# The tail of a mixture-of-experts kernel: last block's order, half copies and final sums rearranged

## The edit

- In the first of the two remaining blocks the transposes of the last block's hidden layer (`turn_hidden`) come after all eight output matmuls, not in their midst, and ScalarE stores before it computes the last GELU.
- The two half outputs go to banks 7 and 6 in place of 4 and 5, VectorE copies them in place of ScalarE, after the gathered sums of tiles 0 to 2. The bias products of all four tiles come before them, and the final products have another order.
- Each token tile has one semaphore for both gathers. VectorE adds a tile's two gathered rows back to back; all four closes come after the last sum.
- GpSimd adds the residual of tiles 0 and 1 (before: 0 to 2), VectorE of tiles 2 and 3 (before: 3). Output stores are issued in the order 0, 2, 1, 3.

```diff
-        HALF = (pb[4][:, 0:D // 2], pb[5][:, 0:D // 2])
+        HALF = (pb[7][:, 0:D // 2], pb[6][:, 0:D // 2])
...
-            for n in range(NT):
+            for n in (0, 2, 1, 3):
                 sp.wait_ge(final_ready[n], 1)
                 sp.dma_start(out[tile(n), :], got[:, n, 0, :]).then_inc(out_stored, 16)
...
+            store_y(2 * last, 0)
             gelu(2 * last + 1, 1, 16 * last + 16)
-            store_y(2 * last, 0)
-            act.wait_ge(y_free[1], 16 * last + 16)
-            for c in range(2):
-                act.wait_ge(half_psum, c + 1)
-                nc.scalar.activation(ysb[:, 1, c * D // 2:(c + 1) * D // 2], HALF[c], ACT.Copy).then_inc(half_taken, 1)
...
-                        .then_inc(y_gathered[n][c], 16)
-            for n in range(NT - 1):
+                        .then_inc(y_gathered[n], 16)
+            for n in range(NT // 2):
                 pool.wait_ge(clipped, n + 1)
                 nc.gpsimd.tensor_tensor(got[:, n, 0, :], got[:, n, 0, :], x_res[:, n, :], ALU.add) \
                     .then_inc(final_ready[n], 1)
...
-            def add_gathered(n, c):
-                dve.wait_ge(y_gathered[n][c], 16)
-                link(nc.vector.scalar_tensor_tensor(cn[:, n, :], got[:, n, c, :], wgot[:, c, n:n + 1],
-                                                    cn[:, n, :], ALU.mult, ALU.add))
-
-            def close(n):
+            def add_gathered(n):
+                dve.wait_ge(y_gathered[n], 32)
+                for c in range(2):
+                    link(nc.vector.scalar_tensor_tensor(cn[:, n, :], got[:, n, c, :], wgot[:, c, n:n + 1],
+                                                        cn[:, n, :], ALU.mult, ALU.add))
+
+            for n in range(NT - 1):
+                add_gathered(n)
+            for c in range(2):
+                dve.wait_ge(half_psum, c + 1)
+                if c == 0:
+                    dve.wait_ge(y_free[1], 16 * last + 16)
+                nc.vector.tensor_copy(ysb[:, 1, c * D // 2:(c + 1) * D // 2], HALF[c]).then_inc(half_taken, 1)
+            add_gathered(NT - 1)
+            for n in range(NT):
                 y = got[:, n, 0, :]
                 dve.wait_ge(last_psum, n + 1)
                 link(nc.vector.tensor_tensor(y, pb[n][:, :], cn[:, n, :], ALU.add))
                 nc.vector.tensor_scalar(y, y, CLIP, -CLIP, ALU.min, ALU.max).then_inc(clipped, 1)
-
-            for n in range(NT):
-                add_gathered(n, 0)
-                if n >= 2:
-                    close(n - 2)
-                if n == NT - 1:
-                    close(n - 1)
-                add_gathered(n, 1)
-            close(NT - 1)
-            dve.wait_ge(clipped, NT)
-            y = got[:, NT - 1, 0, :]
-            nc.vector.tensor_tensor(y, y, x_res[:, NT - 1, :], ALU.add).then_inc(final_ready[NT - 1], 1)
+                if n >= NT // 2:
+                    dve.wait_ge(clipped, n + 1)
+                    nc.vector.tensor_tensor(y, y, x_res[:, n, :], ALU.add).then_inc(final_ready[n], 1)
...
-            output(2 * last, 0, 16 * last + 16, lambda: turn_hidden(2 * last + 1))
+            output(2 * last, 0, 16 * last + 16)
+            turn_hidden(2 * last + 1)
 
             pe.wait_ge(last_ready, 1)
             for n in range(NT):
                 ins = nc.tensor.transpose(XT[:, tile(n)], last_w[:, n, :], ident[:, :])
             ins.then_inc(lastT_psum, 1)
+            for n in range(NT):
+                mm(pb[n][:, :], wselT[:, n, :], b2_sb[:, :], start=True, stop=False, skip_group_check=True)
+
             pe.wait_ge(gelu_done, 2 * last + 2)
             pe.wait_ge(w2_in[1], 16 * last + 16)
+            pe.wait_ge(y_taken, 2 * last + 2)
+            pe.wait_ge(last_taken, 1)
             for c in range(2):
                 for f in range(FT):
                     at = f * D + c * D // 2
                     ins = mm(HALF[c], hT[:, 1, f, :], w2[:, 1, at:at + D // 2], start=(f == 0), stop=(f == FT - 1))
                 ins.then_inc(half_psum, 1)
 
-            for n in range(NT):
-                if n % 2 == 0:
-                    for i in (n, n + 1):
-                        mm(pb[i][:, :], wselT[:, i, :], b2_sb[:, :], start=True, stop=False, skip_group_check=True)
-                for c in range(2):
-                    if n == 0:
-                        pe.wait_ge(half_taken, c + 1)
-                        pe.wait_ge(last_taken, 1)
-                    half = slice(c * D // 2, (c + 1) * D // 2)
-                    ins = mm(pb[n][:, half], last_wT[:, n, :], ysb[:, 1, half], start=False, stop=True,
-                             skip_group_check=True)
-                ins.then_inc(last_psum, 1)
+            for n, c in ((0, 0), (1, 0), (0, 1), (1, 1), (2, 0), (2, 1), (3, 0), (3, 1)):
+                pe.wait_ge(half_taken, c + 1)
+                half = slice(c * D // 2, (c + 1) * D // 2)
+                ins = mm(pb[n][:, half], last_wT[:, n, :], ysb[:, 1, half], start=False, stop=True,
+                         skip_group_check=True)
+                if c:
+                    ins.then_inc(last_psum, 1)
```

More of the change, by code:

```diff
@@ L271, in perceiver_kernel @@
         y_free = [sem(f"y_free{u}") for u in range(2)]
-        y_gathered = [[sem(f"y_gathered{n}_{c}") for c in range(2)] for n in range(NT)]
+        y_gathered = [sem(f"y_gathered{n}") for n in range(NT)]
         half_psum, half_taken = sem("half_psum"), sem("half_taken")
@@ L1776, in turn_hidden, with output @@
                 ins.then_inc(hT_psum, 1)
-            def output(b, u, loaded, between=None):
+            def output(b, u, loaded):
                 pe.wait_ge(gelu_done, b + 1)
@@ L1783, in output @@
                 for f in range(FT):
-                    if between and f == 3:
-                        between()
                     ins = mm(YP[:, :], hT[:, u, f, :], w2[:, u, f * D:(f + 1) * D], start=(f == 0), stop=(f == FT - 1))
```

## What the kernel has to compute

```python
def ffn(h, gate_w, w1, b1, w2, b2):
    x = h.reshape(Bb * Ss, Dd)                       # 512 x 512
    probs = softmax(x @ gate_w.T)
    top2_p, top2_i = top_k(probs, 2)
    w = top2_p / maximum(top2_p.sum(-1, keepdims=True), 1e-10)
    hh = gelu(einsum('nd,edf->nef', x, w1) + b1)     # E = 14, F = 1024
    all_out = einsum('nef,efd->ned', hh, w2) + b2
    moe_out = w[:, 0:1] * all_out[n, top2_i[:, 0]] + w[:, 1:2] * all_out[n, top2_i[:, 1]]
    return clip(x + moe_out, -100.0, 100.0)
x = x + ffn(layernorm(x), ...)
```

## Where the time went without the edit

| what | us |
|---|---|
| median of three runs (lowest, highest) | 483.13 (482.81, 484.28) |
| profiled execution, its own time | 483.13 |
| its span in the trace | 481.4 |
| TensorE busy (share of the span) | 446.3 (93%) |
| VectorE busy | 279.1 (58%) |
| ScalarE busy | 163.1 (34%) |
| GpSimd busy | 52.1 (11%) |
| issue of the eight gathers, first and last start | 460.02, 469.52 |
| last matmuls of the halves into PSUM, start and length of the stretch | 456.32, 7.07 |

### Profiler output for the unedited kernel

One profiled execution on the slowest core, in us unless ns is written; L12 is line 12 of the kernel. 1 busy time (PEld: TensorE's weight loads), 2 busy tenths in 40 slices (PEclk: granted clock), 3 DMA queues, 4 the chain that ended last, 5 costly groups with the idle time before them and its releaser, 6 DMA issues.

```text
span 481.4 us, 8059 instructions
## 1 busy us (share of the span) xinstructions
PE 446.3 (93%) x3103; PEld 325.5 (68%) x3112; DVE 279.1 (58%) x552; ACT 163.1 (34%) x316; POOL 52.1 (11%) x59
## 2 busy tenths in 40 slices
PE   2797999999999999997999898999999999999991
PEld 1464665689898999995867766666666666666660
DVE  5639477874263233158567895556665555566527
ACT  4153135133331132143235353423344444333300
POOL 1300000001311110112030410000000000000064
PEclk9989899999999999999899999999999999999997
DMA  8997499003999739000434277989999999984544
GB/s 272 400 338 263 146 403 324 2 0 139 407 406 406 305 88 372 3 1 1 178 125 157 117 260 237 306 327 367 371 348 335 327 344 336 350 327 175 173 140 144
DMA packets 52382, 116.95 MB, mean 243 GB/s; under 512 B 4834, under 2 KB 4850, under 8 KB 52352
## 3 DMA queue, kind: packets, MB, share of 16 engines
q1 hardware_dynamic: 25984, 67.12, 37.1%
q10 hardware_dynamic: 24800, 44.62, 26.4%
q0 software_dynamic: 1568, 4.79, 3.1%
HBM read 93.98 MB, written 21.50 MB: 240 GB/s over the span
## 4 chain that ended last, share of the span: by engine, by line
PE 80%; DVE 11%; DMA 4%; issue 2%; POOL 1%; ACT 1%; SPq 0%; DVEq 0%; ACTq 0%; POOLq 0%
PE banks L1786 17%; PE banks L1551 8%; PE banks L1763 5%; PE banks L1765 5%; PE banks L1764 5%; PE banks L1615 4%; PE banks L1456 3%; PE banks L1417 3%; PE banks L1385 3%; PE banks L1419 3%; PE banks L1418 3%; DMA A<-in_ctxT 3%; PE banks L1404 2%; PE banks L1633 2%; PE banks L1775 2%
## 5 line engine op out<-in xcount | busy, mean ns | idle before, releaser
L1786 PE MATMUL banks<-w,A 128*128 128x512 f32 x208 | 91.6, 592 | 0.0
L670 ACT ACTIVATE A<-banks,b_sb 128x128 f32<-128x128 f32 x112 | 30.5, 383 | 111.9 <-issue 60.4
L1786 PEld LDWEIGHTS banks<-w,A 128*128 128x128 f32 x208 | 38.5, 190 | 43.1 <-issue 43.0
L1289 DVE COPY A<-banks 128x512 f32<-128x512 f32 x28 | 18.0, 686 | 68.0 <-PE banks L1765 67.8
L1217 DVE TENSOR_TENSOR w_lo<-w,w_hi 128x1024 fp32r<-128x1024 f32 x48 | 55.4, 1216 | 0.0
L1551 PE MATMUL banks<-A,w 128*128 128x128 f32 x384 | 48.1, 283 | 0.0
L603 ACT ACTIVATE w_hi<-w 128x1024 fp32r<-128x1024 f32 x48 | 47.3, 1094 | 0.8 <-ACT A L670 0.8
L1551 PEld LDWEIGHTS banks<-A,w 128*128 128x128 f32 x384 | 45.7, 198 | 0.7
L1763 PE MATMUL banks<-w_hi,xr 128*128 128x512 f32 x100 | 40.1, 401 | 1.5 <-DVE xr L1234 1.5
L1764 PE MATMUL banks<-w_lo,xr 128*128 128x512 f32 x104 | 40.5, 389 | 0.0
L1765 PE MATMUL banks<-w_hi,xr 128*128 128x512 f32 x100 | 39.0, 390 | 0.0
(11 more groups left out here) (288 smaller groups left out, 761.2 us busy)
## 6 DMA issues: line engine op xcount, KB each, us to landing
w<-in_w SPq DMA_DIRECT2D x12, 2048.0 KB, 10.1
w<-in_w ACTq DMA_DIRECT2D x12, 2048.0 KB, 11.2
rows_dram<-att ACTq DMA_DIRECT2D x1, 14592.0 KB, 42.7
A<-in_ctxT SPq DMA_DIRECT2D x8, 1024.0 KB, 10.5
A<-in_ctx SPq DMA_DIRECT2D x8, 1024.0 KB, 8.6
w<-in_w SPq DMA_DIRECT2D x6, 1024.0 KB, 5.8
rows_dram<-A ACTq DMA_DIRECT2D x13, 256.0 KB, 3.2
w<-in_wlT SPq DMA_DIRECT2D x3, 1024.0 KB, 15.2
```

Source lines behind the costliest of these rows:

```text
L670: ins = nc.scalar.activation(hT[:, u, f, :], HT[f // 4][:, tile(f % 4)], ACT.Gelu, bias=b1_sb[:, u, f:f + 1])
L1786: ins = mm(YP[:, :], hT[:, u, f, :], w2[:, u, f * D:(f + 1) * D], start=(f == 0), stop=(f == FT - 1))
```

## A guess before measuring

A chain was taken to set the end: first output's store, GpSimd's eight gathers, VectorE's work until the last store. The last residual add moves from 478.93 to near 480.9, 2.0 us more, giving 485.1 us, range 484.0 to 486.2.

## Timing with the edit

Slower: a run takes 0.59% more time than it did.

The changed kernel took 486.77 us (median of 20 runs) against 483.99 us for the kernel before beside it: ratio 1.0059, 95% interval 1.0041 to 1.0078, that is 2.9 us more (2.0 to 3.8). One of the 20 runs took 1576.52 us and counts as slow; the ratio leaves it out, and the median without it is 486.65. The range of 484.0 to 486.2 did not hold it, though the direction was right. Its profiled execution took 490.43 us with a span of 488.6, so 3.7 us above its own median; it has to be read in two pieces.

The account below looks back on a forecast made before the run.

Parts of the forecast that it names:

- the early store: Last block's first output: eight transposes, 0.88 us, leave the matmul stored, so the store and all gathers come 0.9 us earlier.
- The other outcome that I named: GpSimd's gathers 1.5 to 2 us earlier, VectorE's operations short: 482.6 us, not slower; chances faster 0.05, within 0.3% 0.30.
- the last block's GELU: ScalarE, behind the whole output matmul: starts about 3 us later, but the final matmuls wait for VectorE anyway.
- The row behind the last landing: VectorE after the eighth gather: tile 3's add pair, four closes, two residual adds, about 7.6 us with gaps.
- two overlaps with GpSimd: GpSimd's two residual additions beside VectorE's row stretch its operations, adding 0.5 to 1.0 us.
- The last products: TensorE's last eight matmuls, after about 6 us waiting for copied halves, may be slow and hold a close some 0.4 us.
- The base and the size of the increase: Whole kernel: base 483.13 us plus 2.0 us, the last residual add ending near 480.9 where it ended at 478.93.
- a residual addition moved to VectorE: VectorE's row at the end: each of its two residual adds takes 0.69 us behind the eighth landing.

## Afterwards

### Why the range missed though the mechanism held

Here the tail is the time from VectorE's first copy of the last hidden layer, which both kernels reach alike, to the end. A sum is VectorE's weighted addition of gathered rows to `cn`, a close its addition of a PSUM bank with the clip behind it.

**The cause of the slowdown.** The change is 2 to 3 us slower because VectorE sums and closes the token tiles too late. Before, one close and seven of the eight sums were done or begun at 471.91, and from 473.36 on, about when the eighth gather was in (issued at 469.52, and the others took some 3.6 us), 5.6 us were left. Now the last pair of sums, four closes and two residual additions stand in one row of 8.5 us behind the eighth gather's landing, after VectorE had been idle 1.3, 1.2 and 0.4 us ahead of pairs of sums. With VectorE's, GpSimd's and the store queue's part (and the copies) put back as before, and TensorE's new order and the early store kept, the kernel took 484.36 us against 483.97 (ratio 1.0012, 0.9992 to 1.0032): the loss was gone. Of that part, the copies put back on ScalarE alone gave nothing (486.39 against 483.97, ratio 1.0049), nor did tile 2's residual on GpSimd with the stores in tile order (487.46 against 484.40, ratio 1.0049), which leaves the order of the sums and closes, with the wait for both gathers of a tile. With the copies on ScalarE, two closes moved ahead of the last sums took the tail from 35.2 to 34.0 us, in one profile each; the times, 486.39 and 485.87 us, can't be told apart.

**The early store: right.** I had the first block's store and all gathers come 0.9 us earlier, since eight transposes left its way. They did, 7.8 us into the tail in place of 8.7. VectorE's row starts with the eighth landing, so in the changed kernel this should count in full, though no run put the store alone back. The other outcome that I named, gathers 1.5 to 2 us earlier since fewer sums disturb them, did not come: from first to last issue GpSimd took 9.45 us where it took 9.50. Under the old order of sums the early store bought nothing: the half products began 3.7 us later and ended 5.5 us later, and the first close, which waited 1.59 us for TensorE, came 0.5 us later than before. I had the last block's GELU start about 3 us later and cost nothing, as the last matmuls wait for VectorE anyway. It started 3.6 us later, and in both profiles of the changed kernel TensorE did wait for VectorE's copies.

**The row behind the last landing: right.** I had the last pair of sums, four closes and two residual additions at 7.6 us, since they no longer overlap with the landings (I counted two closes as hidden before; only the first was). 7.6 us plus 0.5 to 1.0 for two overlaps with GpSimd was the sum. It measured 8.5, of which two clips of 0.99 in place of 0.43 are 1.1 us; without them it is 7.4, so 0.2 too much in the row and 0.1 too little in the overlaps nearly cancelled. The Trainium skill, "SBUF — State Buffer", section "SBUF: two separate sides", says that GpSimd and a VectorE operation in a two-port mode, or one with two SBUF inputs, share one pair of ports, which the instruction that starts first holds to its end. The trace agrees in the order of things: the clip that began at 482.67 ended at 483.66, just behind GpSimd's addition of 482.12 to 483.38. Counted from the same point of both kernels, the last addition ended at 480.84 on before's scale in that profile, where I had put 480.9. That is in part luck: the 0.4 us given for TensorE did not come in that profile, and an eighth landing 0.1 us later than I had it, with overlaps near the top of their range, made up for it.

**The last products: mis-sized.** I gave 0.4 us for TensorE's last eight matmuls, slow after a pause of about 6 us. They cost nothing in one profile of the changed kernel and 0.91 us in another, so its tail was 34.9 or 36.0 us against 33.1; the rest of that 1.1 us is an eighth landing 0.15 us later. The two go with the clock: when the half products were slow (8.86 us) the pause was 2.74 us and the last products ran at full clock; when they were fast (7.17 us) the pause was 4.69 us and the last products ran at a mean clock of 0.71. With tile 2's residual on GpSimd it was as in the first (8.67 us, a pause of 2.91, then full clock). The Trainium skill, "TensorE: Matmul & The Clock Gate", section "What's actually happening", says that how many of one kernel's matmuls run at the low clock differs from run to run. The two profiles of the changed kernel agree. In the kernel that kept TensorE's old order under the new tail the pause was 7.13 us, the clock behind it 0.50, the 1.2 GHz level, and the tail 39.8 us.

**The base and the size of the increase: the terms that failed.** I forecast 483.13 + 2.0 = 485.1 us and measured 483.99 + 2.8 = 486.8. So 0.9 of the 1.7 us missed is the base. It was a median of three runs; beside the change the kernel before measured 483.99 over 20 runs, and in a later job 484.40 over 23. The other 0.8 is the increase. The last products account for 0.5 of it in executions where they cost 0.91 us and for none where they cost nothing; what else lies in it isn't shown. With the two tails, 1.9 and 3.0 us more, the base of 483.99 gives 485.9 and 487.0, and the measured 486.77 lies between them. A range of 2.2 us was too narrow for a base whose medians lie 1.3 us apart and whose single runs lie between 480.72 and 486.79.

**What stays open.** The first comparison of the changed kernel with the kernel before gives 2.9 us (2.0 to 3.8), a second, of 12 runs with 23, a ratio of 1.0042, so 2.0 us (1.1 to 3.0), while its two medians, 487.08 and 484.40, lie 2.7 apart. Tails of 1.9 and 3.0 us more cover both, but how often each occurs isn't known from two profiles. Nor is it shown that nothing is lost ahead of the tail. It started 5.3 us later than before in the first profile of the changed kernel and 1.1 in the second, 3.3 with tile 2's residual on GpSimd and 1.5 with the copies on ScalarE; in these four the clock between 20 and 40 us was 0.83. In the other four (the kernel before, either half of the change undone, and two closes ahead of the last sums) it was 0.91, and their tails started within 0.2 us of one another. The kernels with only the copies moved and with two closes moved as well have the same TensorE program and fall on different sides, so I take this for chance, but it isn't shown. One expectation fell: that a residual addition moved to VectorE cost 0.7 us. Put back on GpSimd it saved 0.2 us in the row, since GpSimd's third addition then held up the last clip by 0.56 us, and nothing in the tail, where the eighth landing was 0.2 us later.

### What to carry to other kernels

Work that waits for transfers landing one by one should be taken as they land; grouping it behind the last landing turns idle time between landings into a row at the end, here 8.5 us where 5.6 were left. An operation moved off VectorE to GpSimd at the end is worth only what the overlap with VectorE's own SBUF operations leaves, here 0.2 us of 0.69. And before forecasting a change of half a per cent, take the base from more than three runs and the spread between such medians into the range, and compare traces from a point that both kernels reach alike.

### What was not expected of the hardware

- In the profile of the changed kernel in which TensorE's half products took 1.7 us less, the end came later: the pause behind them was longer, the clock behind that lower and the last products 1.5 us longer.
- VectorE's operations with an input in PSUM did not suffer under GpSimd's additions (0.68 us throughout), its clips from SBUF to SBUF did (0.43 to 0.99), and a pair of sums with two SBUF inputs went from 1.54 to 2.40 us.
- The half products ran at a clock of 1.00 and took 7.07 us in both profiles of kernels that have no bias products ahead of them. Behind 3.7 us of bias products, matmuls with only 14 rows of weights, they took 8.67 to 8.86 us in five profiles of six, with a granted clock of 0.63 to 0.66 in their first 4.5 to 4.8 us, and 7.17 us at 1.00 in one. Why is open.
